# Weights loaded in parts, shorter arithmetic of the first norms, products nobody reads, in a spiking MLP block

**Profile.** How to read it: one execution, slowest core, us unless ns; L and a number is a source line. 1 busy time by engine, 2 the same in 40 slices (tenths; PEclk the granted TensorE clock), 3 DMA queues, 4 the chain that set the end, 5 groups by cost and what they waited for, 6 DMA issues and landing times.

```text
span 1685.6 us, 22831 instructions
## 1 busy us (share of the span) xinstructions
PE 1560.3 (93%) x9300; PEld 906.1 (54%) x9300; DVE 1384.1 (82%) x2044; ACT 816.3 (48%) x701; POOL 98.0 (6%) x88
## 2 busy tenths in 40 slices
PE   0227999999999999999999999999999999999999
PEld 0114555555555555555555555555555555555555
DVE  6997867677776778897899999988888988888881
ACT  0436555555555554564543745544554455445530
POOL 0130000000000000000000101111111011111110
PEclk9968999999999999999999999999999999999999
DMA  9974766665666666455888599999998999999965
GB/s 362 399 267 173 267 253 263 255 238 234 248 260 256 264 252 266 193 211 207 312 295 294 183 330 334 310 291 286 304 304 312 327 311 294 286 284 298 301 216 151
DMA packets 127017, 459.02 MB, mean 272 GB/s; under 512 B 13632, under 2 KB 17216, under 8 KB 126784
## 3 DMA queue, kind: packets, MB, share of 16 engines
q1 hardware_dynamic: 110160, 421.43, 65.1%
q0 software_dynamic: 16320, 36.13, 11.9%
q10 hardware_dynamic: 432, 0.00, 0.0%
HBM read 264.85 MB, written 192.68 MB: 271 GB/s over the span
## 4 chain that ended last, share of the span: by engine, by line
PE 90%; DVE 6%; SPq 2%; DMA 1%; issue 0%; ACT 0%; DVEq 0%; ACTq 0%
PE psum L821 46%; PE psum L804 43%; DVE spikes_mem L437 3%; SPq L190 2%; DMA x_mem<-in_x 1%; PE psum L787 1%; DVE mem L558 1%; DVE tiny L423 0%; ACT mem L330 0%; SPq L200 0%; DVE lif_state L632 0%; DVE spikes_mem L647 0%; DVE x_mem L635 0%; DVE mem L547 0%; DVE h_moments L655 0%
## 5 line engine op out<-in xcount | busy, mean ns | idle before, releaser
L804 PE MATMUL psum<-mem 128*128 128x392 fp8e4 x4512 | 754.4, 329 | 5.9 <-ACT mem L330 3.8
L804 PEld LDWEIGHTS psum<-mem 128*128 128x128 f16 x4512 | 436.8, 97 | 323.3 <-issue 6.0
L558 DVE BATCH_NORM_STATS2 mem<-mem 128x6 f32<-128x392 f32 x768 | 378.1, 555 | 166.6 <-ACT mem L330 158.9
L330 ACT ACTIVATE mem<-psum 128x1568 f32<-128x1568 f32 x188 | 277.6, 1477 | 351.3 <-PE psum L804 346.9
L337 ACT ACTIVATE x_mem<-x_mem,affine 128x1568 f32<-128x1568 f32 x192 | 310.2, 1684 | 55.6 <-DMA x_mem<-h_spill 40.4
L632 DVE SCALAR_TENSOR_TENSOR lif_state<-x_mem 128x784 f32<-128x784 f32 x288 | 269.3, 967 | 67.5 <-ACT x_mem L337 67.4
L635 DVE SCALAR_TENSOR_TENSOR x_mem<-lif_state,x_mem 128x784 f32<-128x784 f32 x288 | 267.5, 967 | 0.6
L821 PE MATMUL psum<-mem,w_hi 128*128 128x392 fp8e4 x1152 | 244.3, 328 | 0.0
L821 PE MATMUL psum<-mem,w_lo 128*128 128x392 fp8e4 x1152 | 244.2, 328 | 0.0
L821 PE MATMUL psum<-spikes_mem,w_hi 128*128 128x392 fp8e4 x1152 | 238.4, 328 | 0.0
L821 PE MATMUL psum<-spikes_mem,w_lo 128*128 128x392 fp8e4 x1152 | 238.3, 328 | 0.0
(11 more groups left out here) (92 smaller groups left out, 376.9 us busy)
## 6 DMA issues: line engine op xcount, KB each, us to landing
h_spill<-mem SPq DMA_DIRECT2D x192, 784.0 KB, 3.7
x_mem<-h_spill SPq DMA_DIRECT2D x96, 1568.0 KB, 12.0
x_mem<-in_x SPq DMA_DIRECT2D x112, 588.0 KB, 11.4
mem<-in_x POOLq DMA_DIRECT2D x60, 588.0 KB, 11.7
out<-mem SPq DMA_DIRECT2D x60, 588.0 KB, 8.8
mem<-in_L_conv_fc_w SPq DMA_DIRECT2D x2, 2304.0 KB, 17.9
mem<-in_x SPq DMA_DIRECT2D x4, 588.0 KB, 14.0
out<-mem SPq DMA_DIRECT2D x4, 392.0 KB, 3.5
```

What stands on the lines that cost most here:

```text
L330: act.activation(stage[:, j % STAGES, :].rearrange("p (t n) -> p t n", t=T), halves[:, j % 2, :, :], ACT.Copy).then_inc(g1_read, 1)
L558: ins = dve.bn_stats(h_stats[:, m, s * T + t, :], stage[:, j % STAGES, t * PN:(t + 1) * PN])
L804: ins = pe.matmul(halves[:, j % 2, t, :], w[:, k, m * P:(m + 1) * P], spikes1[:, s % SPIKE_RING, k, t * PN:(t + 1) * PN], start=(n == 0), ...
```

**Starting point.**

| | before |
|---|---|
| median of 3 runs | 1686.39 us |
| profiled execution: its own time | 1687.44 us |
| its span in the trace | 1685.6 us |
| TensorE (PE) busy | 1560.3 us, 93% |
| VectorE (DVE) busy | 1384.1 us, 82% |
| ScalarE (ACT) busy | 816.3 us, 48% |
| chain that ended last | PE 90%, DVE 6%, SPq 2%, DMA 1% |
| mean granted TensorE clock | 0.985 of full |

**Reference program.**

```python
T, B, C, H, N = 4, 32, 384, 1536, 196      # x: (T, B, C, N) float32
def lif(x_seq):                            # leaky neuron over T, TAU = 1.5, V_TH = 1
    def step(v, x):
        v = v + (x - v) / TAU
        s = (v >= V_TH)
        return v * (1 - s), s
...
def batchnorm(x, gamma, beta):             # per channel, over T, B, N
    mean, var = x.mean((0, 1, 3)), x.var((0, 1, 3))
    return gamma * (x - mean) * rsqrt(var + EPS) + beta
...
z = (x - mean_CN) / sqrt(var_CN + eps)     # per (t, b), over C and N
h = lif(batchnorm(z, fc2_gamma, fc2_beta))
h = einsum('tbcn,hc->tbhn', h, fc1_w) + fc1_b
h = lif(batchnorm(h, fc1_gamma, fc1_beta))
out = x + einsum('tbhn,ch->tbcn', h, fc2_w) + fc2_b
```

**Patch.**

- The first weight is loaded in four parts and the second in three, each right behind a piece of x. The scale of a weight row comes from the sum of its magnitudes, taken by ScalarE with an accumulating activation, and no longer from the maximum, taken by VectorE.
- Constant factors of the first norms' arithmetic are folded into neighbouring operations. ScalarE takes the roots with scale and bias, the first one straight from PSUM. `affine1` is set for the first pair alone, then for the others between the first pair's spikes.
- TensorE computes products that nobody reads, 12 before the sums over partitions, 12 behind them, and 10 after the channels' sums.
- VectorE's part of the second norm (`set_affine2`) comes one job earlier; ScalarE's root stays at its place. The loads of the second norm's parameters and four small operations on them come later.

```diff
+W_PARTS = {(2, t): (0, t) for t in range(4)}
+W_PARTS.update({(5, t): (1, t) for t in range(KC)})
+W_SCALED = (4, 7)
+BUSY = (12, 12, 10)
...
+            def sum_magnitudes(n, i):
+                here, _, rows = w_part(n, i)
+                act.wait_ge(w_loaded[n][i], 16)
+                for j, row in enumerate(range(rows.start, rows.stop)):
+                    if n or row:
+                        act.wait_ge(w_summed, n * HC + row)
+                    act.activation(magnitudes[:, 0:here.shape[2]], here[:, j, :], ACT.Abs,
+                                   accum_out=tiny[:, n, row:row + 1]).then_inc(w_summed, 1)
...
+            act.activation(gn_rstd, psum[:, GN_BANK + 1, 0:G * T], ACT.Sqrt, scale=0.25 / C, bias=eps[:, 0:1]
+                           ).then_inc(root_out, 1)
...
-            def weight_scales(n, w, sc, rows):
-                dve.wait_ge(w_loaded[n], 16)
-                link(dve.tensor_reduce(big, w, AX.X, ALU.max, apply_absolute_value=True))
+            def weight_scales(n, sc, rows):
+                dve.wait_ge(w_summed, HC if n == 0 else HC + KC)
...
             link(dve.tensor_tensor(mu, st[:, 1, :], st[:, 4, :], ALU.add))
-            link(dve.tensor_scalar(mu, mu, 0.5, None, ALU.mult))
...
-            link(dve.tensor_scalar(m2, m2, 1.0 / PN, None, ALU.mult))
...
-            link(dve.tensor_scalar(gn_mean, sums, 1.0 / C, None, ALU.mult))
-            link(dve.tensor_tensor(by_chunk(mu), by_chunk(mu), over_chunks(gn_mean), ALU.subtract))
+            link(dve.scalar_tensor_tensor(out=by_chunk(mu), in0=over_chunks(sums), scalar=-1.0 / C, in1=by_chunk(mu),
+                                          op0=ALU.mult, op1=ALU.add))
...
-            dve.wait_ge(gn_sums, 4)
-            link(dve.tensor_scalar(gn_var, sums, 1.0 / C, EPS, ALU.mult, ALU.add))
...
+            def set_affine1(g0, g1):
+                shape = [P, g1 - g0, T, KC]
...
+                dve.tensor_tensor(scale, rstd, gain1, ALU.mult).then_inc(dve_step, 1)
+                dve.tensor_tensor(shift, moved, gain1, ALU.mult).then_inc(dve_step, 1)
+                count[0] += 2
+                dve.wait_ge(dve_step, count[0])
+                dve.tensor_tensor(shift, shift, offset1, ALU.add).then_inc(affine1_ready, 1)
+
+            set_affine1(pair_of(0), pair_of(0) + 1)
...
+                if t == 1:
+                    set_affine1(pair_of(1), G)
+                elif t == T - 1:
+                    set_affine1(0, pair_of(0))
...
+                if i - 1 in FINAL:
+                    set_affine2(FINAL.index(i - 1))
...
-                    if i == FINAL[q] + 2:
-                        set_affine2(q)
...
+            def stay_busy(count):
+                for i in range(count):
+                    pe.matmul(psum[:, GN_BANK - 1, :], w1_hi[:, 0, 0:P], w1_hi[:, 0, 0:512], start=True, stop=True)
+
+            pe.wait_ge(x_free, G - 1)
+            stay_busy(BUSY[0])
             for n, v in enumerate((mu, tmp_a)):
...
+            stay_busy(BUSY[1])
+            pe.wait_ge(bn_sums, 1)
+            stay_busy(BUSY[2])
```

More of the change, by code:

```diff
@@ L30 @@
 UNITS = 6
-W_AFTER = (2, 5)
+W_PARTS = {(2, t): (0, t) for t in range(4)}
+W_PARTS.update({(5, t): (1, t) for t in range(KC)})
+W1_PART = HC // 4
+W_SCALED = (4, 7)
 RESIDS = 3
@@ L72, in spiking_mlp @@
         ones = sb("ones", [P, P], F32)
+        eps = sb("eps", [P, 2], F32)
         affine1 = sb("affine1", [P, G, 2 * T * KC], F32)
@@ L77, in spiking_mlp @@
         fixed = sb("fixed", [P, 4, HC], F32)
+        beta1 = sb("beta1", [P, KC], F32)[:, :]
         scale2 = sb("scale2", [P, 2, KC], F32)
@@ L133, in spiking_mlp @@
         by_sample = psum[:, :, :].rearrange("p (f t) (b n) -> p f (t b) n", f=2, b=PAIR)[:, :, :, 0:N]
-        GN_BANK = 7
-        w_loaded = [sem("w1_loaded"), sem("w2_loaded")]
+        GN_BANK = 6
+        w_loaded = [[sem(f"w1_loaded{i}") for i in range(4)], [sem(f"w2_loaded{i}") for i in range(KC)]]
+        w_summed = sem("w_summed")
         par1_loaded = sem("par1_loaded")
@@ L148, in spiking_mlp @@
         gn_sums = sem("gn_sums")
-        gn_squared = sem("gn_squared")
+        bn_sums = sem("bn_sums")
+        var_out = sem("var_out")
         root_in = sem("root_in")
         root_out = sem("root_out")
-        affine_part = sem("affine_part")
         affine1_ready = sem("affine1_ready")
@@ L179, in spiking_mlp, with w_part @@
         stored = [sem(f"stored{r}") for r in range(RESIDS)]
+        magnitudes = spikes2_mem[:, 11 * NS:11 * NS + H]
+        def w_part(n, i):
+            if n == 0:
+                rows = slice(i * W1_PART, (i + 1) * W1_PART)
+                return w1_nat[:, rows, :], fc1_w.rearrange("(m p) c -> p m c", p=P)[:, rows, :], rows
+            return w2_nat[:, i:i + 1, :], fc2_w.rearrange("(p k) h -> p k h", k=KC)[:, i:i + 1, :], slice(i, i + 1)
         def dram(a, t, g):
@@ L187, in _, with load_piece @@
         def _(sp):
+            def load_piece(g, r, t):
+                sp.dma_start(x_ring[:, r, t, :, :, :].rearrange("p b k n -> p b (k n)"), dram(x, t, g)
+                             ).then_inc(x_loaded[r][t], 16)
             def load_tile(g, r):
                 for t in range(T):
-                    sp.dma_start(x_ring[:, r, t, :, :, :].rearrange("p b k n -> p b (k n)"), dram(x, t, g)
-                                 ).then_inc(x_loaded[r][t], 16)
+                    load_piece(g, r, t)
             for g in range(G):
@@ L195, in _ @@
                     sp.wait_ge(x_free, g - XRING + 1)
[L196 to L200, removed]
+                for t in range(T):
+                    load_piece(g, g % XRING, t)
+                    if (g, t) in W_PARTS:
+                        n, i = W_PARTS[g, t]
+                        here, there, rows = w_part(n, i)
+                        sp.dma_start(here, there).then_inc(w_loaded[n][i], 16)
             def reload(s):
@@ L238, in store_result @@
                              ).then_inc(stored[n % RESIDS], 16)
-            for i, v in enumerate((fc1_b, fc1_gamma, fc1_beta)):
-                sp.dma_start(par1[:, i, :], v.rearrange("(m p) -> p m", p=P)).then_inc(par1_loaded, 16)
             reload(XRING)
             for s in range(LAST):
+                if s == 1:
+                    for i, v in enumerate((fc1_b, fc1_gamma, fc1_beta)):
+                        sp.dma_start(par1[:, i, :], v.rearrange("(m p) -> p m", p=P)).then_inc(par1_loaded, 16)
                 for m in range(HC):
@@ L288, in _ @@
                 act.dma_start(par2[:, i, :], v.rearrange("(p k) -> p k", k=KC)).then_inc(par2_loaded, 16)
+            def sum_magnitudes(n, i):
[6 more added lines that the diff above has]
+                                   accum_out=tiny[:, n, row:row + 1]).then_inc(w_summed, 1)
+            for i in range(4):
+                sum_magnitudes(0, i)
             act.wait_ge(w_scales, 1)
@@ L293, in _ @@
                                ).then_inc(w_scaled, 1)
+            for i in range(KC):
+                sum_magnitudes(1, i)
             act.wait_ge(w_scales, 2)
@@ L308, in _ @@
                 act.activation(high, psum[:, q % 4, 0:cols], ACT.Copy).then_inc(w_hi_set, 1)
[L310 to L315, removed]
+            act.wait_ge(consts_set, 4)
+            act.activation(eps[:, 1:2], eps[:, 0:1], ACT.Sqrt)
+            act.wait_ge(gn_sums, 4)
+            act.activation(gn_rstd, psum[:, GN_BANK + 1, 0:G * T], ACT.Sqrt, scale=0.25 / C, bias=eps[:, 0:1]
+                           ).then_inc(root_out, 1)
+            act.activation(gn_var, psum[:, GN_BANK + 1, 0:G * T], ACT.Identity, scale=0.25 / C, bias=eps[:, 0:1]
+                           ).then_inc(var_out, 1)
+            act.wait_ge(bn_sums, 1)
+            act.activation(tiny[:, 3, 0:KC], tiny[:, 7, 0:KC], ACT.Sqrt, scale=0.25 / (G * T), bias=eps[:, 0:1]
+                           ).then_inc(root_out, 1)
             def normalise(s, e):
@@ L319, in normalise @@
                 r, g = s % XRING, pair_of(s)
+                act.wait_ge(affine1_ready, 1 if s == 0 else 2 if s < XRING else 3)
                 act.wait_ge(x_loaded[r][t], 16 * (G // XRING + s // XRING))
@@ L345, in keep_pieces @@
                                    ).then_inc(first_read, 1)
-            act.wait_ge(affine1_ready, 1)
             normalise(0, 0)
@@ L371, in affine2_root @@
             def affine2_root(q):
-                root(2 + q, tiny[:, 3, 2 * q:2 * q + 2], tiny[:, 2, 2 * q:2 * q + 2])
+                at = slice(2 * q, 2 * q + 2)
+                act.wait_ge(root_in, q + 1)
+                act.activation(tiny[:, 3, at], tiny[:, 2, at], ACT.Sqrt).then_inc(root_out, 1)
             for i in range(END_JOBS):
@@ L418, in link @@
                 dve.wait_ge(dve_step, count[0])
-            def weight_scales(n, w, sc, rows):
-                dve.wait_ge(w_loaded[n], 16)
-                big = tiny[:, 0, 0:rows]
-                link(dve.tensor_reduce(big, w, AX.X, ALU.max, apply_absolute_value=True))
```

(110 more changed lines are left out.)

**Outcome.** The edit saved 0.55% of the run time.

The changed kernel takes 1677.8 us (median of 6 runs, 1677.16 to 1679.87) against 1686.8 us for the kernel before (median of 6, 1685.93 to 1690.42): ratio 0.9945, 95% interval 0.9935 to 0.9955, or 9.0 us less.

| stretch | before, us | after, us | gain, us |
|---|---|---|---|
| start to end of x's statistics | 118.47 | 117.28 | 1.2 |
| from there to the first product | 16.78 | 14.48 | 2.3 |
| its first 96 matmuls | 18.59 | 15.93 | 2.7 |
| next 3840 matmuls and the wait behind them | 642.43 | 642.70 | -0.3 |
| last 672 matmuls of the first product (the passage) | 117.76 | 112.82 | 4.9 |

What follows compares the result with a forecast made beforehand. Transfers bound the kernel up to 110 us, then one VectorE chain up to the first product; gains of 3.6 + 2.7 + 2.0 = 8.3 us gave 1678.1 us, range 1675.0 to 1681.8.

Steps and rivals of the forecast that it cites:

- the saving in the first pass: Up to the end of x's statistics: sums of magnitudes move to ScalarE, statistics follow the transfers, gain capped at about 3.6 us.
- the chain: VectorE's operations from 118.5 us to the first product at 135.25 us: folding and fewer links save about 2.7 us.
- the clock: First product's start: TensorE kept busy beforehand starts at the high clock, worth 2.8 us, of which 2.0 us counted.
- That step: After 154 us, also over the passage at 914 us, TensorE runs without gaps; the earlier second norm brings nothing.
- The risk that the forecast named here: Second norm: six waits for early-requested roots stop TensorE about 2 us each, losing 12 us, about 1690 us; slower given 0.03.
- The term that failed: End of x's load: 1.08 MB left at 110 us, at 108 GB/s over the next 10 us, lands near 112.7 us.
- The discount of 0.8 us: First product's start: 2.0 of 2.8 us counted, since filling the table's rest (about 1.2 us) precedes the third piece's spikes.

Runs made afterwards that it cites:

- the variant with stops of 2.29, 0.98 and 0.44 us: The changed kernel with the second norm's moments at their new place but scale and shift two jobs behind: 1680.01 us, ratio 0.9959.

**Why the total was right, and one step behind it wrong.**

The forecast was 1678.1 us, the measured time 1677.8 us. The total agreed because three terms and one omission cancelled, which is luck: the saving in the first pass was put 2.4 us too high, the chain 0.4 us too high, the clock 0.7 us too low, and a net gain from the second norm, 3.4 us by the traces and 4.1 to 4.6 us by the runs, was not foreseen at all.

**The main cause of the gain, which the forecast denied.** The largest part of the 9.0 us gained, about 4 us, comes from VectorE's second-norm operations being done earlier, which removed a stop of TensorE. The forecast said that TensorE runs without gaps after 154 us, also over the passage from the first product to the second, so that an earlier second norm brings nothing. That step failed: the chain had been read only from 870 us on, and the row that the step rested on starts at 914 us. At 856 us TensorE of the kernel before stood 3.85 us (and 2.08 us before 796 us, a wait that both kernels have). VectorE ran counts, neuron steps and a spike operation of 1.78 us ahead of the eight small operations that give a chunk its scale and shift; ScalarE waited 7.14 us for those, with the copy that would have freed PSUM behind that wait in its queue. TensorE then ran about 3.4 us at 1.2 GHz, which cost another 1.7 us. With the second norm's operations put back in the changed kernel, it took 1682.4 in place of 1677.8 us and showed the same 7.14 and 3.85 us; with nothing but these operations moved in the kernel before, it took 1682.7 in place of 1686.7 us. With scale and shift alone one job sooner and the moments at their old place, it took 1677.0 us: the place of scale and shift is what decides. In the passage this is worth 4.9 us, and 1.2 us of it are given back in the second product, which starts early enough to wait 0.83 us for ScalarE, busy with ten scaling operations. The risk that the forecast named here, VectorE asking for the root one job early and stopping TensorE for 2 us each time, did not come: VectorE waited for roots 2.0 us in all between 780 and 940 us, 1.1 us at the longest, and TensorE's stop in the passage was 0.58 us.

**First pass: mechanism right, size wrong.** The forecast said that transfers cap what VectorE gains by giving up two reductions of 4.93 us, and put the cap at 3.6 us; it was 1.2 us (end of the statistics at 118.47 before, 117.28 after). With the two reductions (maxima of the weights) back on VectorE they ended at 118.61 us and the kernel took 1680.2 us. The term that failed was the landing of the last piece, taken as 112.7 us from the total rate; that 1.5 us for its statistics then gives 114.2 us, where the forecast put 114.8 us, changes little. The last group of three statistics began at 115.8 us, and a piece for which VectorE waited at 105.2 us was already some 3 us late. The rate falls to 26 to 40 GB/s from 113 us on, what one or two of 16 engines move. The Trainium skill, DMA: Bandwidth & Descriptors, "iDMA fabric", says, within an explanation that it calls unconfirmed, that a bulk load runs at the pace of its slowest engine. The trace agrees: whole pieces landed about 3 us behind the total rate.

**Chain of the first norms: 2.7 us forecast, 2.3 us measured** (16.78 to 14.48 us). Fewer links and a table for one pair only do what was said. This was read from the two traces; no run tested it by itself.

**The clock: 2.0 us forecast, 2.7 us measured** for the first 96 matmuls, from their start to the next matmul 18.59 against 15.93 us. Without the 34 unread products the kernel took 1680.2 us, its first 17 matmuls at a granted clock of 0.50. How soon the clock rises by itself varies: in the trace of the kernel before with only the second norm's operations moved, the same 96 matmuls took 17.42 us in place of 18.75 us, so one pair of traces gives this term only to about 1.3 us. The discount of 0.8 us for filling the rest of the table ahead of the third spikes was too much: at that place it took about 0.5 us and TensorE did not wait for it.

**What to carry to other kernels.**

- A wait in an in-order queue also holds what stands behind it. When an engine must wait for a small result, look at which copy behind that wait frees another engine's buffer, and let the producer make the result before its bulk work.
- Read the whole span for gaps of the limiting engine before calling it gapless; one list of its waits, longest first, would have shown this stop of 3.85 us.
- The time at which a load lands is not bytes over total rate: look for a wait for a late piece, and read the last microseconds, where here one or two transfer engines still moved data.

**What the runs showed that was not expected.**

- A stop of 3.85 us on TensorE cost 5.6 us in the kernel before: behind it the granted clock was 0.50 for about 3.4 us. In the changed kernel with the second norm's operations put back it was 0.50 for about 3.1 us behind the same stop. In the variant with stops of 2.29, 0.98 and 0.44 us no clock was lost.
- The first 12 unread products raised the clock only for the first sum over partitions (0.90 us, where the second sum took 1.54 us at the low clock), and VectorE did not wait for it. The clock was at 0.50 again from 120.6 us on, after TensorE had idled since 118.8 us. The 22 that follow made the product start at 2.4 GHz. Whether the first 12 can go was not tried.
- Statistics that follow the transfers piece by piece took 0.50 us each, those that ran behind landed data 0.469 us, so an engine that has caught up with its loads looks almost as busy as one that limits.
